# Row sums of the attention weights with the queries on the partitions, and p_hi read from SBUF

**Trace summary.** The page is one execution under the profiler, slowest core; times in us unless marked ns, Lnnn a source line. Parts: engine busy times, 40 slices in busy tenths (PEclk is TensorE's granted clock), DMA queues, the critical chain, the costliest instruction groups (busy, mean ns, idle before and its releaser), DMA issues.

```text
span 191.6 us, 2725 instructions; the slowest of 8 cores (188.4 to 191.6 us)
## 1 busy us (share of the span) xinstructions
PE 170.0 (89%) x891; PEld 142.9 (75%) x891; DVE 121.8 (64%) x331; ACT 77.2 (40%) x150; POOL 83.2 (43%) x74
## 2 busy tenths in 40 slices
PE   6867959599099997499999999999999999999994
PEld 6765738388088785478878978898888898988873
DVE  2389968589275993073963641927436856688863
ACT  2284830977603561443330372064422163334420
POOL 1256899999995999969900100110010000200000
PEclk9999999879859999669999999999999999999999
DMA  6798593000000000000000000000000000010215
GB/s 134 224 340 271 84 269 108 2 0 0 0 5 0 0 0 0 0 0 3 0 2 3 0 0 0 0 3 0 2 0 3 0 0 2 0 58 0 109 55 219
DMA packets 5677, 9.08 MB, mean 47 GB/s; under 512 B 928, under 2 KB 1696, under 8 KB 5664
## 3 DMA queue, kind: packets, MB, share of 16 engines
q1 hardware_dynamic: 5664, 8.92, 15.6%
HBM read 6.82 MB, written 2.10 MB: 47 GB/s over the span
## 4 chain that ended last, share of the span: by engine, by line
PE 62%; POOL 24%; DVE 5%; DMA 4%; issue 2%; ACT 1%; SPq 0%; POOLq 0%
PE bank L655 16%; PE bank L656 16%; PE bank L657 16%; POOL p_term L301 10%; POOL p_sum L304 5%; PE bank L775 4%; PE bank L776 4%; DMA ae_f<-adj_ext_dram 4%; POOL p_sum L296 3%; POOL h_lo L288 2%; PE bank L740 2%; PE bank L788 2%; POOL rstd L279 2%; PE bank L660 1%; DVE bn L1002 1%
## 5 line engine op out<-in xcount | busy, mean ns | idle before, releaser
L301 POOL TENSOR_SCALAR p_term<-v_row,col_c,col_b 128x512 f32<-128x512 f32 x12 | 24.9, 2072 | 0.0
L309 POOL TENSOR_TENSOR r_norm<-sq_lm,minus_half 128x2 f32<-128x2 f32 x4 | 2.7, 689 | 38.7 <-DVE sq_lm L1130 38.7
L1112 DVE SCALAR_TENSOR_TENSOR z_lo<-z_hi,bank 128x512 fp32r<-128x512 f32 x16 | 10.8, 685 | 13.2 <-ACT z_hi L479 13.2
L279 POOL TENSOR_TENSOR rstd<-var,minus_half 128x2 f32<-128x2 f32 x7 | 5.0, 708 | 31.2 <-DVE var L1012 31.2
L775 PE MATMUL bank<-z_hi 128*128 128x256 f32 x64 | 16.0, 289 | 0.0
L304 POOL TENSOR_TENSOR p_sum<-p_sum,p_term 128x512 f32<-128x512 f32 x12 | 15.4, 1282 | 1.0
L776 PE MATMUL bank<-z_hi,z_lo 128*128 128x256 f32 x64 | 15.5, 282 | 0.0
L479 ACT ACTIVATE z_hi<-bank 128x512 fp32r<-128x512 f32 x16 | 9.5, 600 | 13.7 <-PE bank L657 12.4
L655 PE MATMUL bank<-p_hi,ha_hi 128*128 128x512 f32 x32 | 14.7, 460 | 0.0
L1002 DVE BATCH_NORM_STATS2 bn<-x_res 128x6 f32<-128x512 f32 x16 | 10.6, 682 | 5.5 <-DMA x_res<-x_dram 5.5
L656 PE MATMUL bank<-p_lo,ha_hi 128*128 128x512 f32 x32 | 13.9, 435 | 0.0
(11 more groups left out here) (142 smaller groups left out, 482.4 us busy)
## 6 DMA issues: line engine op xcount, KB each, us to landing
x_res<-x_dram SPq DMA_DIRECT2D x8, 256.0 KB, 6.4
out_dram<-x_res SPq DMA_DIRECT2D x7, 256.0 KB, 2.1
k_both<-w_v_dram SPq DMA_DIRECT2D x4, 256.0 KB, 7.6
x_res<-w_o_t_dram SPq DMA_DIRECT2D x4, 256.0 KB, 7.5
h<-w_lang_t_dram SPq DMA_DIRECT2D x2, 512.0 KB, 10.1
k_both<-w_grav_t_dram SPq DMA_DIRECT2D x2, 512.0 KB, 6.7
ae_f<-adj_ext_dram SPq DMA_DIRECT2D x1, 258.0 KB, 6.9
adjz<-adj_dram SPq DMA_DIRECT2D x1, 256.0 KB, 9.1
```

What stands on the lines that cost most here:

```text
L279: pool.tensor_tensor(rstd[:, layer, n], var[:, layer, n], minus_half[:], ALU.pow).then_inc(s_rstd[layer], 1)
L301: pool.tensor_scalar(p_term[:, j % 2], v_row[:, n % 2], col_c[:, n, j:j + 1], col_b[:, n, j:j + 1], ALU.max, ALU.mult).then_inc(s_part, 1)
L1112: dve.scalar_tensor_tensor(out=z_lo[:, e], in0=z_hi[:, e].bitcast(fp32), scalar=-2.0, in1=z_bank[kind, i, e][:], op0=ALU.mult, op1=ALU.add ...
```

**Starting point.**

| | before |
|---|---|
| time, median of 3 runs | 205.65 us (192.66 to 205.75) |
| profiled execution, its own time | 193.31 us |
| its span, slowest core (all cores 188.4 to 191.6) | 191.6 us |
| PE busy | 170.0 us (89%) |
| DVE busy | 121.8 us (64%) |
| POOL busy | 83.2 us (43%) |
| ACT busy | 77.2 us (40%) |
| chain that ended last | PE 62%, POOL 24%, DVE 5%, DMA 4% |

**Computes.**

```python
h = jnp.maximum(_layernorm(x, axis=-1), 0.0)
q = jnp.einsum('c,bcn->bn', wq, h)
k = jnp.einsum('c,bcn->bn', wk, h)
scores = q[:, None, :] + k[:, :, None]
scores = jnp.where(scores > 0, scores, 0.01 * scores)
att = jax.nn.softmax(scores, axis=-1)          # over n, for each m
agg = jnp.einsum('bcn,bmn->bcm', h, att)
x = x + jax.nn.relu(jnp.einsum('oc,bcm->bom', adj, agg) + bm[None, :, None])
```

**Modification.** Z is now made by DVE with the queries on the partitions: TensorE spreads q' into a row (`less_row`), ACT makes two rows c and b of it (`q_rows`) and a column of v (`v_column`), and `z_part` makes one block of 128 x 512 and its row sum in one instruction. The sums on GpSimd, their transpose and `z_total` go. `p_high` reads the row v from an SBUF copy; `p_low` still reads it from PSUM. The transfer of adj and the making of its high and low parts are split in two halves. The order of every engine's list and the assignment of the banks are new.

```diff
-            def load_ae():
-                sp.dma_start(ae_f[:], adj_ext.rearrange("(t p) n -> p t n", p=128)).then_inc(s_aef, 16)
+            def load_ae(t):
+                sp.dma_start(ae_f[:, t], adj_ext.rearrange("(t p) n -> p t n", p=128)[:, t]).then_inc(s_aef[t], 16)
...
-            def p_first(n):
...
-            def p_add(n, j):
...
             def v_exp(n):
                 act.wait_ge(s_kr, n + 1)
+                if n:
+                    act.wait_ge(s_phi, NB * n)
+                act.activation(v_row[:], kr_bank[n][:], ACT.Exp, scale=SLOPE - 1.0).then_inc(s_vrow, 1)
+                act.activation(kr_bank[n][:], kr_bank[n][:], ACT.Exp, scale=SLOPE - 1.0).then_inc(s_vexp, 1)
+
+            def v_column(n):
+                act.wait_ge(s_arg, n + 1)
+                act.activation(col_v[:, n], k_pos[:, n], ACT.Exp, scale=SLOPE - 1.0).then_inc(s_colv, 1)
+
+            def q_rows(n):
+                act.wait_ge(s_qr, n + 1)
                 if n >= 2:
-                    act.wait_ge(s_part, (2 * NB - 1) * (n - 1))
-                act.activation(v_row[:, n % 2], kr_bank[n][:], ACT.Exp, scale=SLOPE - 1.0).then_inc(s_vrow, 1)
-                act.activation(kr_bank[n][:], kr_bank[n][:], ACT.Exp, scale=SLOPE - 1.0).then_inc(s_vexp, 1)
+                    act.wait_ge(s_zsum, NB * (n - 1))
+                act.activation(c_row[:, n % 2], qr_bank[n][:], ACT.Exp, scale=1.0 - SLOPE).then_inc(s_crow, 1)
+                act.activation(qr_bank[n][:], qr_bank[n][:], ACT.Exp, scale=SLOPE).then_inc(s_brow, 1)
...
+            def less_row(n, *free):
+                ready(*free)
+                pe.wait_ge(s_arg, n + 1)
+                pe.wait_ge(s_ident, 2)
+                for j in range(NB):
+                    mm = column_to_row(qr_bank[n][:, j * 128:(j + 1) * 128], q_less[:, n, j:j + 1])
+                mm.then_inc(s_qr, 1)
...
-            def total(n, *free):
...
             def p_high(n, j):
                 c = NB * n + j
-                dve.wait_ge(s_vexp, n + 1)
+                dve.wait_ge(s_vrow, n + 1)
...
-                dve.tensor_scalar(p_hi[:, c % RING], kr_bank[n][:], col_c[:, n, j:j + 1], None, ALU.max
+                dve.tensor_scalar(p_hi[:, c % RING], v_row[:], col_c[:, n, j:j + 1], None, ALU.max
                                   ).then_inc(s_phi, 1)
...
-            def z_total(n):
-                dve.wait_ge(s_tt, n + 1)
-                dve.tensor_reduce(z_sum[:, n], tt_bank[n][:].rearrange("p (j n) -> p j n", j=NB), AX.X, ALU.add
-                                  ).then_inc(s_zsum, 1)
+            def z_part(n, j):
+                dve.wait_ge(s_colv, n + 1)
+                dve.wait_ge(s_crow, n + 1)
+                dve.wait_ge(s_brow, n + 1)
+                if NB * n + j >= 2:
+                    dve.wait_ge(s_zsum, NB * n + j - 1)
+                dve.scalar_tensor_tensor(out=z_term[:, j % 2], in0=c_row[:, n % 2], scalar=col_v[:, n, j:j + 1],
+                                         in1=qr_bank[n][:], op0=ALU.max, op1=ALU.mult,
+                                         accum_out=z_sum[:, n, j:j + 1]).then_inc(s_zsum, 1)
...
# TensorE's list, samples 0 and 1 of the first layer
-            k_row(1, s_halo, 4)
-            total(0, s_qmax, 2)
-            attend(0, 0, s_plo, 4)
-            adj_h(2, 0, s_zsum, 1)
...
-            attend(0, 1, s_halo, 8)
-            q_row(2, s_rz, 1)
-            total(1, s_plo, 8)
-            attend(1, 0, s_qmax, 3)
+            k_row(1, s_rz, 1)
+            attend(0, 0, s_qmax, 2)
+            attend(0, 1, s_plo, 4)
+            adj_h(2, 0, s_halo, 7)
...
+            less_row(1, s_x1[0], 1)
+            attend(1, 0, s_plo, 8)
+            q_row(2, s_x1[1], 1)
+            attend(1, 1, s_ovlo, 4)
```

More of the change, by code:

```diff
@@ new lines, in adjacency_two_layer_kernel @@
+        wov_bank = {1: bank[4], 0: bank[6], 3: bank[0], 2: bank[2]}
+        qt_bank = {0: bank[5], 1: bank[2], 2: bank[1], 3: bank[2]}
+        qr_bank = {0: bank[5], 1: bank[2], 2: bank[4], 3: bank[0]}
+        kr_bank = {0: bank[1], 1: bank[7], 2: bank[6], 3: bank[5]}
+        rz_bank = {0: bank[7], 1: bank[6], 2: bank[4], 3: bank[2]}
+        num_bank = {(0, 0): bank[2], (0, 1): bank[1], (1, 0): bank[7], (1, 1): bank[0], (2, 0): bank[3],
+                    (2, 1): bank[2], (3, 0): bank[6], (3, 1): bank[2]}
@@ new lines, in adjacency_two_layer_kernel @@
+        g_bank = {(LANG, 0): bank[4], (LANG, 1): bank[6], (GRAV, 0): bank[6], (GRAV, 1): bank[3],
+                  (LANG, 2): bank[0], (LANG, 3): bank[3], (GRAV, 2): bank[1], (GRAV, 3): bank[2]}
+        gt_bank = {(LANG, 0): bank[4], (LANG, 1): bank[3], (GRAV, 0): bank[3], (GRAV, 1): bank[6],
+                   (LANG, 2): bank[3], (LANG, 3): bank[2], (GRAV, 2): bank[2], (GRAV, 3): bank[0]}
+        rl_bank = {0: bank[0], 1: bank[7], 2: bank[1], 3: bank[4]}
+        kt_bank = {0: bank[2], 1: bank[4], 2: bank[1], 3: bank[0]}
@@ L138, in adjacency_two_layer_kernel @@
+        kv_bank = {(0, 0): bank[0], (0, 1): bank[3], (1, 0): bank[5], (1, 1): bank[6], (2, 0): bank[5],
+                   (2, 1): bank[6], (3, 0): bank[5]}
+        last_bank = {0: bank[6], 1: bank[7]}
+        s_aef = [sem("s_aef0"), sem("s_aef1")]
+        s_adjl, s_bm, s_gs = sem("s_adjl"), sem("s_bm"), sem("s_gs")
         s_w = [[sem(f"s_w{k}{c}") for c in range((NB, NB, 2, 2)[k])] for k in range(4)]
@@ L225, in _ @@
             load_x(0, 0)
+            load_ae(0)
             load_x(0, 1)
-            load_ae()
+            load_ae(1)
             load_weight(V, 0)
@@ L329, in _ @@
             norm_scale(0, 1)
-            p_first(0)
-            p_add(0, 1)
             h_low(1, 0)
             h_low(1, 1)
-            p_add(0, 2)
             norm_scale(0, 2)
-            p_add(0, 3)
+            norm_scale(0, 3)
             h_low(2, 0)
-            p_first(1)
             h_low(2, 1)
[L340 to L344, removed]
+            weight_low(LANG, 0)
+            weight_low(LANG, 1)
+            weight_low(LANG, 2)
+            weight_low(LANG, 3)
+            norm_scale(1, 0)
             h_low(3, 0)
             h_low(3, 1)
[L347 to L356, removed]
+            weight_low(GRAV, 0)
+            weight_low(GRAV, 1)
             norm_scale(1, 1)
-            weight_low(GRAV, 1)
             weight_low(GRAV, 2)
             weight_low(GRAV, 3)
[L361 to L364, removed]
             norm_scale(1, 2)
             norm_scale(1, 3)
+            adj_mask()
             inverse_norm(0)
@@ L539, in _ @@
             ha_high(0, 1)
+            ha_high(0, 2)
+            weight_high(V, 3)
+            weight_high(O, 3)
+            v_column(0)
+            ha_high(0, 3)
+            q_rows(0)
             v_exp(0)
@@ L549, in _ @@
             h_make(2)
+            rz_rows(0)
+            columns(1)
+            v_column(1)
+            ha_high(1, 0)
             h_high(2, 0)
-            h_high(2, 1)
-            columns(1)
             v_exp(1)
-            ha_high(1, 0)
-            wov_high(3)
             ha_high(1, 1)
+            weight_high(LANG, 0)
             ha_high(1, 2)
             ha_high(1, 3)
-            weight_high(LANG, 0)
             weight_high(LANG, 1)
+            weight_high(LANG, 2)
+            h_high(2, 1)
@@ L561, in _ @@
+            wov_high(3)
+            relu_bias(0, 0)
             weight_high(GRAV, 0)
[L562 to L565, removed]
+            relu_bias(0, 1)
             weight_high(LANG, 3)
             h_make(3)
+            q_rows(1)
             h_high(3, 0)
             h_high(3, 1)
-            weight_high(GRAV, 3)
-            relu_bias(0, 0)
-            relu_bias(0, 1)
+            h2_make(0)
             columns(2)
@@ L574, in _ @@
             ha_high(2, 0)
+            weight_high(GRAV, 1)
             ha_high(2, 1)
             ha_high(2, 2)
-            v_exp(2)
-            ha_high(2, 3)
-            rz_rows(1)
-            h2_make(0)
+            ha_high(2, 3)
+            ht_high(0, 0)
+            rz_rows(1)
+            ht_high(0, 1)
+            relu_bias(1, 0)
+            relu_bias(1, 1)
+            v_exp(2)
+            v_high(0, 0)
+            v_high(0, 1)
+            h2_make(1)
+            v_column(2)
+            v_column(3)
@@ L581, in _ @@
             columns(3)
+            ht_high(1, 0)
+            ht_high(1, 1)
             ha_high(3, 0)
+            gate_exps()
             ha_high(3, 1)
             ha_high(3, 2)
-            relu_bias(1, 0)
-            relu_bias(1, 1)
             ha_high(3, 3)
[L588 to L593, removed]
             v_exp(3)
+            q_rows(2)
             rz_rows(2)
-            gate_exps()
+            weight_high(GRAV, 2)
@@ L597, in _ @@
+            q_rows(3)
+            weight_high(GRAV, 3)
             z_high(0, LANG, 0)
+            z_high(0, LANG, 1)
+            z_high(0, LANG, 2)
             relu_bias(2, 0)
+            z_high(0, LANG, 3)
             relu_bias(2, 1)
[L600 to L603, removed]
```

(363 more changed lines are left out.)

220 lines of the change are left out of this document (44 added, 176 removed).

**Outcome.** The kernel now needs 8.4% less time.

| | before | after |
|---|---|---|
| time, median of 4 runs each | 199.39 us (192.66 to 205.75) | 177.23 us (175.66 to 178.35) |
| ratio after / before, 95% interval | | 0.9161 (0.9037 to 0.9284) |
| profiled execution, its own time | 193.31 us | 177.61 us |
| its span, slowest core | 191.6 us | 175.4 us |

The ratio is of undisturbed runs; two of the four before (205.65 and 205.75 us) and one of the four after (178.35 us) were disturbed, so the medians should not be divided. The change is faster by 8.4%.

The account below looks back on a forecast made before the run. TensorE was taken to set the end, held up in the first layer by GpSimd: 8.6 + 2.3 + 5 = 16 us open, about half kept back, so 8 to 9 us off 193.3 us gives 184.5 us, range 178 to 196 us.

Parts of the forecast that it names:

- TensorE sets the end, so the time can only come from the first layer: Whole kernel: TensorE never waits from about 80 us on, so any gain must come from the first layer.
- Each long stop is followed by a stretch of matmuls at 0.43 us, about 5 us in three stretches: TensorE, first layer: 512-column matmuls take 0.43 instead of 0.24 us after long stops; three stretches of 8 to 12, about 5 us.
- The 16 p_hi fall from 0.74 towards 0.46 us, Z's blocks cost 0.74 us, and DVE and ACT gain about 5 us each: DVE and ACT: Z adds 11.8 us, p_hi saves 4.5 us, four reductions go; each engine gains about 5 us of work.
- The fuller DVE and the new handing-on of banks keep about half of the 16 us that lie open: First layer: of 8.6 + 2.3 + 5 = 16 us open, about half is kept back, leaving 8 to 9 us off.
- DVE will be the new releaser of attend and of the next sample's matmuls: First 70 us: DVE, already close to full in parts, becomes what attend and the next sample's matmuls wait for.

**Why the prediction was right on the side and short on the size.**

The forecast was faster, 184.5 us, with 178 to 196 us as the range. It came out faster, at 177.23 us, 0.8 us below the range's low end; by the ratio, 8.4% less where about 4.6% had been forecast from the profiled run.

**The main cause.** GpSimd made the attention weights a second time and summed them, 48.6 us of work in its one queue, and TensorE waited 8.6 us for the sums and 2.3 us for the low parts of h that stood behind them. With the sum cut to one block of four and the lists otherwise left as they were, the kernel took 180.93 us, 0.9386 (0.9339 to 0.9432) of the time before. With 28 such operations put back into the changed kernel, on spare rows that nothing reads, it took 197.45 us, more than before the change. But that alone does not give the measured time: with Z moved to DVE and the old lists kept, the kernel took 195.14 us, 1.0113 of the time before. The relief of GpSimd opens the gain, and the new lists with their banks, which make the row of q' early and put Z's blocks where DVE has time, keep it.

**TensorE sets the end, so the time can only come from the first layer.** Right. From 80 us on it is busy throughout in both traces, save for some 2.6 us at the end, and 10.3 of the 16.2 us are its stops.

**Each long stop is followed by a stretch of matmuls at 0.43 us, about 5 us in three stretches.** Right in the mechanism and in the size. Before, stops of 2.1 us, of 4.6 us, and of 2.0 and 1.9 us in close succession were followed by 8, 10 and 8 matmuls of 512 columns at 0.43 us (the lower level, 1.2 GHz), 26 in all, which at 0.2 us each is an estimate of 5.2 us. Not all of it was won: after, one stop of 3.0 us is followed by 11 of them, and the granted clock is 0.66 from 30 to 40 us on that core. TensorE's busy time fell by 5.9 us with the same 891 matmuls.

**The 16 p_hi fall from 0.74 towards 0.46 us, Z's blocks cost 0.74 us, and DVE and ACT gain about 5 us each.** Right in the single prices: 479 ns and 741 ns, plus 83 ns for each row sum, which the sum had left out. The Trainium skill, "VectorE: DVE Perf Modes", section "Why PSUM operands drop a tier", says that a PSUM operand keeps an fp32 operation at the plain rate, since the faster mode needs both read ports of SBUF and PSUM has only one for DVE; this case's trace agrees in the direction, 743 ns from PSUM against 479 ns from SBUF. The totals were smaller than forecast: DVE gained 2.2 us and ACT 3.6 us. The prices above and the four reductions that went make 5.6 us for DVE, and other operations on it became shorter by the rest; why was not tested. With p_hi reading PSUM again, and so waiting for ACT's second exponential, the kernel took 179.15 against 177.23 us, and the median span of all cores in its executions was 175.6 against 172.1 us.

**The fuller DVE and the new handing-on of banks keep about half of the 16 us that lie open.** This is the step that failed. In the sum they kept nothing: about 16 us had been counted as open, and the span fell by 16.2 us. Z's work on DVE cost nothing that can be measured: leaving out three quarters of it in the changed kernel gave 176.17 us, 0.9133 (0.9095 to 0.9171) against 0.9161 (0.9037 to 0.9284), and a median span of all cores of 172.4 against 172.1 us. DVE is over 85% busy from 40 to 70 us, and yet Z is hidden: sample 0's blocks end 3 us before TensorE takes up the reciprocal, and TensorE's stop at a block of Z is 0.3 us on the slowest core and 0.5 us at most on the others. The argument had taken an engine's busy share for its place on the path. That place is what counts: p_hi back at 0.74 us, 4.2 us of DVE work with a later start, did add 3.5 us to the median span, and in the old lists 6 us of Z's work cost 8.9 us.

That the whole of the 16 us came out is in part luck. Of the stops counted in it, 10.1 of 10.9 us went. Stops that are new or longer come to 3.9 us, of which 3.0 us are the stop behind the load of x, which the new order made, with 11 slow matmuls after it. Against that went 4.2 us of stops that the sum had not counted. The largest of them also came from GpSimd's queue. In the chain of the kernel before (start us, us, what), `rstd` of the second layer's statistics follows a sum on GpSimd, ACT makes `h` from it, and TensorE takes up `h`; the last row is TensorE's wait for it (total us, times, longest us):

```profile
75.92 1.26 POOL p_sum L304
77.17 0.68 POOL rstd L279
78.15 1.53 ACT h L456 x2
79.82 1.94 PE bank L740 x8
```

```profile
PE bank L740 <- ACT h L456: 1.9, 1, 1.9
```

**DVE will be the new releaser of attend and of the next sample's matmuls.** Half right. Most of TensorE's remaining waits name DVE, but attend waits for it nowhere on that core, and the longest wait (3.0 us, for a low part of the product of W_V and W_O) comes from a late load of x, which took 9.13 us on that core, and whose statistics the new list of DVE puts ahead of that low part. On core 0 the same load took 7.30 us, and TensorE's stop behind it 1.2 us. The two cores' lines from 30 to 40 us, the slower first (window, length, busy us of PE, PEld, DVE, ACT, POOL, granted clock, DMA share, GB/s):

```profile
30.00:40.00 10.00, 7.39 (x23) 6.02 (x24) 7.70 (x25) 5.31 (x14) 2.05 (x3) 0.66 0.02 5
```

```profile
30.00:40.00 10.00, 8.88 (x45) 7.42 (x46) 10.00 (x31) 7.91 (x19) 4.79 (x5) 1.00 0.00 1
```

The first core's span is 175.4 us, core 0's 171.8 us. That this load now sets the slowest core is read from one trace; no run moved it, and none put the low part back ahead of the statistics.

**What stays open.** The new lists, the new banks and the split transfer of adj were not run apart from each other. By the code, an early Z needs a bank that the old assignment gives to other work, so lists and banks come together. Of the split the traces show only that the first product with adj starts at 9.12 us instead of 10.78 us. And Z in the old lists was tried at one place, the old one; another place in those lists might cost less.

**What to carry to other kernels.**

Work that is moved off a blocked engine is worth what the queue behind it was worth, and it is given back where it lands unless its new place is free: price the move by the place in the receiving engine's list, not by that engine's busy share. To tell the two apart, cut the work and leave the lists alone, then put idle work of the same size into the new kernel: here 180.93 us and 197.45 us, against 195.14 us for the move in the old lists and 177.23 us for the move with the new ones. On an engine with one queue, a result that nobody waits for can still be the most expensive thing in it.

**What the runs showed of the hardware that was not expected.**

In the kernel before, GpSimd needs 2.07 us for a 128x512 maximum and product with two scalars of each partition, longer than for its addition of two tensors of that size (1.28 us), and 2.8 times what DVE needs in the kernel after for the same two operations and a row sum (0.74 us, and 0.08 us to read the sum).

The same load of x (one sample's half, 128x512) took 9.13 us on one core and 7.30 us on another of the same execution. 1.8 us on the load and on the stop behind it became 3.6 us on the span (175.4 against 171.8 us): after the longer stop the clock fell (0.66 from 30 to 40 us), and 11 matmuls at 0.43 us cost some 2 us, an estimate from 0.2 us each; after the shorter one it did not fall (1.00). The other cores of that execution fall in line: after stops of 0.9 to 1.6 us the granted clock from 30 to 40 us was 1.00, after stops of 2.1 and 2.8 us it was 0.83.

Some of DVE's operations were longer while GpSimd was loaded: with the 28 operations put back on spare rows, p_hi from SBUF took 544 ns instead of 479 ns, while p_lo from PSUM took 738 ns, against 740 ns.
